# A graph-attention kernel: another order of its units, and other steps for its loads

**Profiler page.** How to read it: one execution, slowest core, us unless ns; L and a number is a source line. 1 busy time by engine, 2 the same in 40 slices (tenths; PEclk the granted TensorE clock), 3 DMA queues, 4 the chain that set the end, 5 groups by cost and what they waited for, 6 DMA issues and landing times.

```text
span 1403.9 us, 33786 instructions
## 1 busy us (share of the span) xinstructions
PE 1270.7 (91%) x11846; PEld 868.1 (62%) x11846; DVE 1165.2 (83%) x2831; ACT 1123.0 (80%) x2170; POOL 837.6 (60%) x1205
## 2 busy tenths in 40 slices
PE   2478997999989998999988999899999999899996
PEld 2345664577656775567655776557755677556654
DVE  5479897988889887998889888798888988898873
ACT  3378896887969888888878879698887988888872
POOL 1035575765757566675657657586566756574563
PEclk9889999999999999999999999899999999999998
DMA  6685459553796449844596437954398444953341
GB/s 220 164 179 106 103 126 206 110 117 88 156 187 120 115 99 178 173 106 106 113 204 143 107 99 140 188 124 115 91 183 173 115 107 106 202 107 74 68 91 46
DMA packets 459784, 184.52 MB, mean 131 GB/s; under 512 B 360672, under 2 KB 442976, under 8 KB 459616
## 3 DMA queue, kind: packets, MB, share of 16 engines
q1 hardware_dynamic: 459616, 182.36, 61.1%
HBM read 64.82 MB, written 33.55 MB: 70 GB/s over the span
## 4 chain that ended last, share of the span: by engine, by line
PE 58%; DVE 11%; ACT 10%; DMA 9%; issue 8%; POOL 3%; SPq 2%; DVEq 0%; ACTq 0%; POOLq 0%
PE t_ps L636 15%; PE s_ps L625 11%; PE o_ps L658 8%; PE side_ps L771 7%; PE side_ps L711 5%; DMA k_op<-qk_next 4%; ACT probs L828 3%; DMA h_t<-h 3%; DVE probs L1007 3%; PE side_ps L750 3%; PE o_ps L664 3%; PE side_ps L737 2%; ACT probs_t L834 2%; POOL probs L1182 1%; ACT h L852 1%
## 5 line engine op out<-in xcount | busy, mean ns | idle before, releaser
L1007 DVE CUSTOM_DVE_ANT_0 probs<-s_ps,mask_add 128x1024 f32<-128x1024 f32 x504 | 615.4, 1221 | 145.3 <-PE s_ps L625 135.0
L828 ACT ACTIVATE probs<-probs,neg_max 128x1024 f32<-128x1024 f32 x504 | 582.1, 1155 | 112.7 <-DVE neg_max L1007 111.0
L1182 POOL TENSOR_TENSOR probs<-probs 128x256 f16<-128x256 f32 x504 | 353.3, 701 | 393.9 <-DVE probs L1023 393.9
L636 PEld LDWEIGHTS t_ps<-ident,probs 128*128 128x128 f32 x3024 | 357.9, 142 | 167.8 <-issue 68.5
L636 PE MATMUL t_ps<-ident,probs 128*128 128x128 f32 x3024 | 430.3, 277 | 30.7 <-ACT probs_t L834 20.1
L834 ACT COPY probs_t<-t_ps 128x512 f32<-128x512 f32 x512 | 297.3, 581 | 88.7 <-PE t_ps L636 79.5
L625 PE MATMUL s_ps<-k_op,q_op 128*128 128x512 f16 x1024 | 312.7, 388 | 31.2 <-DMA k_op<-qk_next 30.7
L1014 DVE COPY probs_t<-t_ps 128x256 f32<-128x256 f32 x512 | 211.2, 413 | 3.7 <-PE t_ps L636 2.9
L658 PE MATMUL o_ps<-probs_t,v_op 128*32 128x256 f32 x3072 | 205.4, 385 | 2.0 <-DVE o L1035 1.6
L1023 DVE CAST probs<-probs 128x256 f16<-128x256 f32 x504 | 167.2, 332 | 0.6 <-DMA probs_t<-probs 0.6
L625 PEld LDWEIGHTS s_ps<-k_op,q_op 128*128 128x128 f16 x1024 | 86.3, 99 | 125.6 <-DVE neg_max L1007 52.8
(11 more groups left out here) (89 smaller groups left out, 1330.7 us busy)
## 6 DMA issues: line engine op xcount, KB each, us to landing
x_in<-in_x SPq DMA_DIRECT2D x64, 256.0 KB, 3.1
qk_next<-qk SPq DMA_DIRECT2D x64, 256.0 KB, 2.4
q_op<-qk_next SPq DMA_DIRECT2D x60, 256.0 KB, 4.6
k_op<-qk_next SPq DMA_DIRECT2D x60, 256.0 KB, 5.3
probs_t<-probs SPq DMA_TRANSPOSE x512, 2.4
out<-base SPq DMA_DIRECT2D x32, 256.0 KB, 2.4
v_next<-m SPq DMA_DIRECT2D x24, 256.0 KB, 2.4
v_op<-v_next SPq DMA_DIRECT2D x16, 384.0 KB, 4.4
```

The source lines that it names most:

```text
L636: mm = pe.transpose(t_ps[:, half, P * j:P * j + P], probs_of(u)[:, P * k:P * k + P], ident32[:, :])
L828: nc.scalar.activation(at, at, ACT.Exp, bias=neg_max[:, u:u + 1], scale=-1.0, accum_out=row_sum[:, u:u + 1]).then_inc(r.sems["exp"], 1)
L1007: nc.vector.tensor_tensor_reduce(out=probs_of(u), in0=s_ps[:, u % 2, :], in1=mask_add[:, 2 * qb + qt, :], scale=-1.0, scalar=3e38, op0=ALU ...
L1182: nc.gpsimd.tensor_tensor(probs16[:, u % 4, 1, :], probs_of(u)[:, KT * P:N], probs16[:, u % 4, 0, :], ALU.subtract).then_inc(r.sems["plo"], 1)
```

**Timings so far.**

- time, median of 3 runs (range): 1409.39 us (1407.27 to 1409.98)
- the profiled execution: its own time, its span: 1405.68 us, 1403.9 us
- busy, share of the span: TensorE matmuls: 1270.7 us, 91%
- VectorE: 1165.2 us, 83%
- ScalarE: 1123.0 us, 80%
- GpSimd: 837.6 us, 60%
- mean granted TensorE clock: 0.975
- DMA packets, bytes: 459784, 184.52 MB

**Reference program.**

```python
h = relu(layernorm(x))                                  # x: (8, 1024, 256)
q, k, v = split_heads(h @ W.T + b)                      # 8 heads of 32
scores = where(adj == 0, -inf, q @ k.T / sqrt(32))
x = x + (softmax(scores) @ v) @ Wo.T + bo
h = relu(layernorm(x))
x = x + deg * (h @ Wi.T + b) + adj @ (h @ Wj.T)
```

**Modification.** All units of one group of four heads come first (all rows), then those of the other group. The tables of steps are new: of the four tail jobs of a batch, one is in the batch itself and three in the next. The loads of the second group's q and k are at steps 4 to 19 of the own batch, those of the first group's of the next batch at steps 40 to 47 and 52 to 59, in two halves of the nodes; each step now issues one such DMA, where it issued two. v is loaded at steps 1 and 21. The q and k of odd batches have a DRAM tensor of their own, so that the next batch's may be stored while this one's are read. The first x tiles of a round are loaded in the round before. Left out of the diff are the renaming of the x and h_t buffers (`flip` starts a round on the other buffer of the pair, from the second round on, as nine norms come before it) and the slices of o16 by the new block order.

```diff
@@ -60,17 +60,23 @@
 def unit(u):
-    return (u // 8) % 2, u // 16, (u // 2) % GH, u % 2
-FRONT = ((6, 7, 9, 11), (18, 23, 27, 31), (24, 35, 39, 43), (34, 47, 51, 53))
-TAIL = ((34, 52, 55, 57), (44, 57, 59, 61), (5, 12, 13, 15), (8, 15, 17, 19))
-SUMS = (21, 25, 29, 33, 37, 41, 45, 49)
+    return u // 32, u // 8 % QB, u // 2 % GH, u % 2
+def block_of(k):
+    return k % BLOCKS // QB, k % QB
+FRONT = ((22, 25, 27, 29), (30, 33, 35, 37), (36, 39, 41, 43), (42, 45, 47, 49))
+TAIL = ((51, 58, 59, 61), (1, 8, 9, 13), (3, 14, 15, 17), (11, 18, 19, 21))
+SUMS = (23, 28, 31, 36, 44, 53, 55, 57)
 PV = (10, 10, 12, 12, 14, 14, 16, 16)
@@ -79,10 +85,8 @@
 KT = 6
-PV_BEFORE = (10, 10, 11, 11, 12, 12, 13, 13)
 FRONT_ALONE = tuple(tuple(8 + 4 * n + i for i in range(4)) for n in range(4))
-TAIL_ALONE = (None, None, (1, 10, 11, 12), (5, 14, 15, 16))
+TAIL_ALONE = (None, (1, 8, 9, 10), (2, 11, 12, 13), (5, 14, 15, 16))
 SUMS_ALONE = tuple(range(17, 25))
 PV_ALONE = (10, 10, 10, 10, 11, 11, 11, 11)
@@ -95,7 +99,11 @@
-LOAD_QK = (57, 58, 59, 60), (0, 1, 2, 3)
+LOAD_SECOND = (4, 6, 8, 10, 13, 15, 17, 19)
+LOAD_FIRST = (40, 41, 42, 43, 44, 45, 46, 47), (52, 53, 54, 55, 56, 57, 58, 59)
+LOAD_V = 1, 21
 class Plan:
@@ -103,12 +111,14 @@
-    def __init__(self, prev, own, front, front_steps=FRONT, tail_steps=TAIL, sums=SUMS, last_pv=PV_BEFORE, steps=UNITS):
+    def __init__(self, prev, own, front, front_steps=FRONT, tail_steps=TAIL, sums=SUMS, last_pv=PV, steps=UNITS, flip=0):
         self.prev, self.own, self.front = prev, own, front
         self.front_steps, self.tail_steps, self.last_pv, self.steps = front_steps, tail_steps, last_pv, steps
+        self.flip = flip
         self.relus, self.split = ((-4, -3), -2) if own else ((-4, -4), -3)
-        self.tails = [2, 3] * prev + [0, 1] * own
+        self.tails = [1, 2, 3] * prev + [0] * own
         fronts = range(4) if front else ()
         self.norms = sorted([("front", n) for n in fronts] + [("tail", m) for m in self.tails], key=self.turn_step)
@@ -129,6 +139,11 @@
     def turn_step(self, job):
         return self.front_steps[job[1]][0] if job[0] == "front" else self.tail_steps[job[1]][1]
+    def turns_at(self, s):
+        done = [self.turn_step(j) - 2 if j[0] == "front" else self.tail_steps[j[1]][0] + 1 for j in self.norms]
+        return [i for i, at in enumerate(done) if at == s]
     def fill(self, kind, index):
         return [p[1:] for p in self.pieces].index((kind, index)) + 1
@@ -191,7 +206,7 @@
             out |= {"tp": 2 * UNITS, "qk1": 16 * QK_DMAS, "vop0": 16, "vop1": 16, "vhop0": 16, "vhop1": 16}
         if self.front:
             out |= {"qk32": 8, "qkhi": 8, "qklo": 8, "v32": 4, "vhi": 1, "vlo": 1, "qkept": 64, "kkept": 64, "vkept": 64,
-                    "qk0": 16 * QK_DMAS * (1 if self.own else 2)}
+                    "qk0": 16 * QK_DMAS * 2}
         return {n: v for n, v in out.items() if v}
@@ -224,6 +242,7 @@
+    qk_other = nc.dram_tensor("qk_other", (2, 2, KC, P, N), F16, kind="Internal").ap()
@@ -467,10 +489,10 @@
-                batch = b + 1 if kind == "front" else (b - 1 if n >= 2 else b)
+                batch = b + 1 if kind == "front" else (b if n == 0 else b - 1)
@@ -480,15 +502,15 @@
-            def keep_qk(r, n, which):
-                if n == 0 and r.plan.own:
-                    sp.wait_ge(*r.count("qk1", 16 * QK_DMAS))
+            def keep_qk(r, n, which, b):
+                if n == 0 and r.known("qk1", 0):
+                    sp.wait_ge(*r.count("qk1", 0))
                 sp.wait_ge(*r.count("qklo", 2 * n + which + 1))
-                sp.dma_start(qk_rows[which][:, :, 2 * P * n:2 * P * n + 2 * P],
+                sp.dma_start(qk_of[(b + 1) % 2][which].rearrange("a g p n -> p (a g) n")[:, :, 2 * P * n:2 * P * n + 2 * P],
                              qk16[:, which, :, :, :].rearrange("p a g n -> p (a g) n")
                              ).then_inc(r.sems[("qkept", "kkept")[which]], 16)
@@ -506,17 +528,17 @@
                     sp.wait_ge(*r.count("vlo", 1))
                     sp.dma_start(v16_rows, v16).then_inc(r.sems["vkept"], 16)
-            def load_qk(r, g, done, rows, nodes=slice(0, N)):
-                for which, part, to in ((0, rows // 2, q_op), (1, rows % 2, k_op)):
-                    sp.dma_start(to[DH * rows:DH * rows + DH, GH * g:GH * g + GH, nodes],
-                                 qk_dram[which, part, g].rearrange("(h p) n -> p h n", p=DH)[:, :, nodes]
-                                 ).then_inc(done, 16)
+            def load_qk(batch, g, done, which, rows, nodes=slice(0, N)):
+                part, to = ((rows // 2, q_op), (rows % 2, k_op))[which]
+                sp.dma_start(to[DH * rows:DH * rows + DH, GH * g:GH * g + GH, nodes],
+                             qk_of[batch % 2][which, part, g].rearrange("(h p) n -> p h n", p=DH)[:, :, nodes]
+                             ).then_inc(done, 16)
             def load_v(r, g):
                 sp.wait_ge(*r.count("vkept", 0))
-                if r.known("pv", g - 1):
-                    sp.wait_ge(*r.count("pv", g - 1))
+                if r.known("pv", 0):
+                    sp.wait_ge(*r.count("pv", (-QB, 0)[g]))
                 sp.dma_start(v_op[:, g, :, :], v_rows[:, 0:KT, P * g:P * g + P]).then_inc(r.sems[("vop0", "vop1")[g]], 16)
                 sp.dma_start(v_op16[:, g, :, :, :].rearrange("p a t c -> p (a t) c"),
                              v16_rows.rearrange("p a t c -> p (a t) c")[:, :, P * g:P * g + P]
@@ -539,48 +561,51 @@
                              base[:, 2 * i:2 * i + 2, :]).then_inc(r.sems[("stored0", "stored1", "stored", "stored")[i]], 16)
             def a_round(r, b):
-                for i in range(0 if r is SETUP else 2):
-                    load_x(r, i, b)
                 for s in range(r.plan.steps):
                     for u in r.plan.unit_at(s, 2):
                         turn_probs(r, u)
-                    if r.plan.own and s in LOAD_QK[1]:
-                        if s == LOAD_QK[1][0] and r.known("scores", 0):
+                    if r.plan.own and s in LOAD_SECOND:
+                        i = LOAD_SECOND.index(s)
+                        if i == 0 and r.known("scores", 0):
                             sp.wait_ge(*r.count("scores", 0))
-                        load_qk(r, 1, r.sems["qk1"], LOAD_QK[1].index(s))
-                    if r.plan.own and r.plan.front and s in LOAD_QK[0]:
-                        if s == LOAD_QK[0][0]:
-                            sp.wait_ge(*r.count("qkept", 64))
-                            sp.wait_ge(*r.count("kkept", 64))
-                            sp.wait_ge(*r.count("scores", UNITS - 8))
-                        load_qk(r, 0, r.sems["qk0"], LOAD_QK[0].index(s))
+                        load_qk(b, 1, r.sems["qk1"], 1 - i // 4, i % 4)
+                    for half in range(2):
+                        if r.plan.own and r.plan.front and s in LOAD_FIRST[half]:
+                            i = LOAD_FIRST[half].index(s)
+                            if i == 0:
+                                sp.wait_ge(*r.count("qkept", 32 * half + 32))
+                                sp.wait_ge(*r.count("kkept", 32 * half + 32))
+                                sp.wait_ge(*r.count("scores", UNITS // 2))
+                            load_qk(b + 1, 0, r.sems["qk0"], 1 - i // 4, i % 4, slice(N // 2 * half, N // 2 * half + N // 2))
                     for g in range(KC):
-                        if r.plan.own and s == (1, PV_BEFORE[-1] - 7)[g]:
+                        if r.plan.own and s == LOAD_V[g]:
                             load_v(r, g)
-                    for i, _ in r.plan.norms_at(s, -2):
+                    for i in r.plan.turns_at(s):
                         if i + 2 < len(r.plan.norms):
                             load_x(r, i + 2, b)
+                        elif r.next:
+                            load_x(r.next, i + 2 - len(r.plan.norms), b + 1)
                     for order, _ in r.plan.norms_at(s, -1):
                         turn_h(r, order)
                     for n in r.plan.piece_at(s, "q", 2):
-                        keep_qk(r, n, 0)
+                        keep_qk(r, n, 0, b)
                     for n in r.plan.piece_at(s, "k", 2):
-                        keep_qk(r, n, 1)
+                        keep_qk(r, n, 1, b)
                     for n in r.plan.piece_at(s, "v", 2):
                         keep_v(r, n)
                     if r is SETUP and s == FRONT_ALONE[1][3] + 2:
                         sp.wait_ge(*r.count("qkept", 32))
                         sp.wait_ge(*r.count("kkept", 32))
-                        for rows in range(4):
-                            load_qk(r, 0, r.sems["qk0"], rows, slice(0, N // 2))
+                        for i in range(8):
+                            load_qk(0, 0, r.sems["qk0"], i // 4, i % 4, slice(0, N // 2))
                     for i in r.plan.piece_at(s, "a", 2):
                         if i % 2:
```

(83 more changed lines are left out.)

**Forecast.** TensorE was taken to bound mid-batch and to lose time at batch borders; 30 us (k_op), 15 (h_t) and 8 (clock) make 53 off, 15 given back, so 1371 us, range 1352 to 1396; faster by over 0.2% at 0.88.

**Outcome.** Change in run time: -1.4%.

The kernel after takes 1387.86 us (median of 4 runs, 1385.74 to 1392.2); the kernel before took 1408.7 us beside it (4 runs). The ratio is 0.9856, with a 95% interval of 0.983 to 0.9882: 21 us less, where 38 were forecast.

What follows compares the result with a forecast made beforehand.

Steps and rivals of the forecast that it cites:

- TensorE bounds the middle of a batch: Mid-batch: TensorE is busy for all of 774 to 794 us and loses time only at the border between batches.
- 30 us off TensorE's waits for k_op: At batch borders: of 40.2 us of waits for k_op, 30 us go; the one starting the first batch stays.
- 15 us for h_t: Of 24.9 us of waits for h_t, 15 us go; those of SETUP and occasional ones at steps 8 to 21 stay.
- 8 us for the clock: At seven borders: the lowered clock costs about 1.7 us in ten, some 8 us in all as an estimate.
- the 15 us that were to be given back: Given back because VectorE and ScalarE will bind in some steps, and REST has three tails instead of two: 15 us.
- the 53 of the forecast: Sum of the expected savings on k_op, h_t and clock: 53 us, against 75.5 us of TensorE idle between 80 and 1360.
- The way to a slower time: Tails packed into steps 1 to 21: h_t waits and VectorE falling behind return over 53 us, ending at 1418; slower 0.09.
- REST with one tail more: After the last batch: REST has three tails instead of two, the first round one less; within the 15 us given back.

**Why the time fell by half of what was forecast.**

**The main cause.** The kernel became 21 us faster because the loads of q and k no longer come in a bunch at the border between batches. With these loads cut to 16 of 1024 nodes each, the old order takes 1383.4 us and the new one 1382.7 us: the bytes at the border cost 21.5 us in the old order, and 5 us or less in the new one, and order and tables give nothing beside that. With the loads put back to the border in the new order the kernel takes 1401.1 us, 4 us under the kernel before beside it.

**TensorE bounds the middle of a batch.** Supported. Where a third of the units had VectorE's work cut in the middle of each batch, the time stayed at 1386.5 us, so VectorE doesn't set the pace there. TensorE's own work wasn't cut.

**30 us off TensorE's waits for k_op, the tile that the loads of k fill.** Too much. The forecast took them from 40.2 us, but that sum counts the wait of the first unit of the first batch twice, once for the matmuls and once for the weight load. In the kernel before (first the matmuls, then the weight load, with the idle time before each in brackets):

```profile
71.21 1.89 PE L625 MATMUL s_ps<-k_op,q_op 128*128 128x512 f16 x4 [9.18 <-DMA k_op<-qk_next]
```

```profile
71.20 0.13 PEld L625 LDWEIGHTS s_ps<-k_op,q_op 128*128 128x128 f16 x2 [9.46 <-DMA k_op<-qk_next]
```

TensorE's matmuls waited 30.7 us, 9.2 of them there; at the borders there were 21.5 us, and all of them went (a wait of 9.2 us is left).

**15 us for h_t, the transposed h that a DMA brings.** Mis-sized both ways. The waits of q and k for h_t went from 24.9 to 2.8 us, but the messages' went from 7.0 to 25.1 us, as they now come one step behind the DMA that turns their h. The forecast counted on the DMAs that turn h being rid of the loads, but it isn't the loads that hold the messages up: with the loads cut to 16 nodes in the new order, the messages still waited 25.3 us; moved two or three steps behind the turn, they waited 7.4 us.

**8 us for the clock.** Right in size: TensorE's busy time fell by 7.3 us for the same 11846 matmuls, and the mean granted clock rose from 0.975 to 0.985. In stretches of 5 us it was below 1.00 at each of the seven borders before, and at three of them after.

**The step that failed is the 15 us that were to be given back.** What went away in all is 21.5 and 22.1 us of waits and 7.3 us of clock, 50.9 us, close to the 53 of the forecast. What was given back is 30 us (50.9 less the 21 that were gained), twice what was allowed. In TensorE's own waits it is, above all, 18.1 us for the messages' h_t, 10.1 us for VectorE's copies of transposed probabilities, 5.3 us for its output tiles and 3.2 us for ScalarE's copies. An engine's idle time is worth only as much as the other engines have room in the same stretch. The old order shows it by itself: with its loads cut, 37.2 us of waits for k_op and h_t and 9.4 us of TensorE's busy time went, 14.0 us of waits for VectorE's copies and 7.7 us of waits for ScalarE came, and the time fell by 21.5. VectorE, busy for 42.7 of 50 us around one border while TensorE stood there, was then busy for 45.5 us; in the new order, which has a third tail (output product and messages of two row tiles) in these steps, it is busy for 46.5.

In the new order two limits stand in for each other in the steps of the three tails: the wait of the messages for h_t, and VectorE. Moving the messages two or three steps behind the turn took 17.7 us from the waits for h_t, and the time stayed at 1387.7 us. Cutting 20 us from VectorE's copies in these steps gave 1386.1 us. Both together gave 1376.0 us, some of it by a granted clock of 0.988 instead of 0.985. That the two work only together is shown by these times; through which waits wasn't, and which part of the remaining 18 us of the 30 each smaller wait holds wasn't settled.

One border of the kernel after shows both limits side by side (TensorE's instructions in order of time, idle time before each in brackets):

```profile
710.78 0.44 PE L661 MATMUL t_ps<-ident,probs 128*128 128x128 f32 x2 [1.22 <-DVE probs_t L1039]
711.05 0.59 PE L650 MATMUL s_ps<-k_op,q_op 128*128 128x512 f16 x2
712.77 0.85 PE L661 MATMUL t_ps<-ident,probs 128*128 128x128 f32 x6 [1.12 <-ACT probs_t L859]
...
735.75 1.47 PE L775 MATMUL side_ps<-w,h_t 128*128 128x512 f16 x6 [1.01 <-DMA h_t<-h]
```

Between the first two output products TensorE waits for VectorE, and then for a copy of ScalarE, which had itself stood idle for 1.93 us until VectorE's maxima came. Some 25 us later TensorE waits for h_t, and there VectorE runs dry in turn (1.45 us until TensorE's next scores). So if the first wait is taken away, TensorE may only reach the second one sooner.

The section Optimization Strategy of the Trainium skill's page Perfetto Trace Analysis says to find the gaps on the engine of interest within a regime, and to make what blocks them start sooner or end sooner. The gaps of these traces are found that way, but here the measurement sets a limit to the rule: the gaps of the kernel after with the largest sum, those for h_t, were closed for 17.7 of their 25.1 us, and the time stayed within 0.2 us.

**The way to a slower time** (TensorE waits for h_t three times a batch, 3 us each, and VectorE falls behind) came true in kind and not in size: 18 waits in the eight batches, 1.0 us each on average, and two of 3.7 us in REST, the part that finishes the last batch. With VectorE's share it held back some of the gain without turning it.

**REST with one tail more**, which the forecast counted among the costs, is about even. What follows the last border grew by 6.4 us, and the first border came 10.9 us sooner, but some of that is the loads'. With the loads cut in both orders, the first border came at 219.4 us in the old one and at 212.4 us in the new one, 7.0 us sooner, and what follows the last border took 42.1 and 48.3 us, 6.2 us more.

**What to carry to other kernels.**

Before the idle time at a stall is counted as gain, look at how busy the other engines are in the same stretch: what they use the stall for comes back as new waits. A wait can stand in the rows of both the matmuls and the weight loads, so add it once. A single long wait in the "longest" column may be the start of the kernel, so subtract it before the total is put down to every border. When taking away each of two waits alone changes nothing, take both away in one run before either is called harmless.

**What the runs showed of the hardware.**

Halving the columns of 154 casts on VectorE (float32 to float16 within SBUF, in the steps of the tails) took little from them: all casts together went from 178.5 to 173.3 us, some 34 ns for each one that was cut, where an undisturbed cast takes 0.28 us whole and 0.21 us halved. In that run the casts of both sizes took from 207 to 896 ns. Its timeline shows when one is long. VectorE:

```profile
732.28 0.78 DVE L1050 CAST probs<-probs 128x128 f16<-128x128 f32 x1
...
734.40 0.21 DVE L1050 CAST probs<-probs 128x128 f16<-128x128 f32 x1
```

GpSimd in the same stretch:

```profile
731.82 1.16 POOL L404 TENSOR_TENSOR h<-h 128x512 f16<-128x512 f32 x1
...
734.69 0.68 POOL L1212 TENSOR_TENSOR probs<-probs 128x256 f16<-128x256 f32 x1 [0.87 <-DVE probs L1050]
```

The cast that met GpSimd's subtraction took 0.78 us and ended at 733.06, 0.08 us behind that subtraction (731.82 + 1.16 = 732.98); the one that ran while GpSimd was idle took 0.21 us. The Trainium skill's page SBUF — State Buffer, section "SBUF: two separate sides", says that VectorE, in an instruction of a mode with two ports, and GpSimd take a shared pair of ports as an exclusive lock, which whoever starts first holds for its whole instruction. These two casts agree with it; which mode they ran in, no trace here shows. Less work in a cast that meets GpSimd's instruction freed little time here.
